# Layer 1's edge logits: the leaky bend taken apart into a linear and a positive part, and the work around it dealt out anew

## The diff under test

- The leaky bend becomes `slope*e + (1-slope)*max(e,0)`. The sum over a head of `slope*att*e` is linear, so it is computed once for each node (`xl` part) and by the attribute weights, and rides along: a row of the table has 260 columns in place of 256, and the attribute weights have four columns more. The part of `xr` is the same for all edges of a target and is left out (it falls out of the softmax).
- In a batch, half 0 is bent by ScalarE (Relu) and multiplied by GpSimd; half 1 is bent and multiplied in one instruction of VectorE. TensorE sums the attributes' four linear columns (four small matmuls), VectorE adds them to the gathered ones, into the 65th column of each head, and the reduction takes 65 columns.
- GpSimd makes all four one-hot tiles of a batch (VectorE's half is gone), and its loop begins with the multiplication.
- TensorE's loop has its sums for half 0 ahead of the spreading of the maxima and those for half 1 behind it; turning the one-hots comes ahead of turning the logits of half 0, no longer behind. ScalarE's loop begins with its copies of the turned one-hots, then the bend; the weighing comes last.
- In `l1_nodes` GpSimd multiplies `xl` by the slope times `att`, VectorE reduces it, and the store of the table waits for that.

```diff
@@ Gather
+        for k in range(BATCH):                      # was BATCH // 2
             ins = eng.tensor_scalar(at(self.onehot[b], k, P), self.net.columns[:, :], self.column(b, self.placed.near, k),
                                     None, ALU.is_equal)
         ins.then_inc(self.hot_ready, 1)
-    def hot_half(self, eng, q, i, b):
...
@@ gat_edges, vector
-            ends = (add(0), (4, fall), add(1), late) if UNITS > 1 else (late, hot, (4, fall), add(0), add(1))
+            ends = (add(0), (4, fall), (3, lambda q, i, b: logits.take_linear(dve, q, i, b)),
+                    (3, lambda q, i, b: logits.reduce(dve, q, b, 0)), add(1), late) if UNITS > 1 else (late, hot, (4, fall), add(0), add(1))
             if UNITS > 1:
-                skewed(dve, hot, *units[:UNITS], (4, raise_first), early, *units[UNITS:], (4, raise_second), middle, *ends)
+                skewed(dve, *units[:UNITS], (4, raise_first), early, *units[UNITS:], (4, raise_second), middle, *ends)
@@ gat_edges, tensor
-            skewed(pe, *([(3, turn_logits(1))] if UNITS > 1 else []), (4, add), (1, lambda q, i, b: logits.blocks(pe, q)), (3, spread),
-                   (1, lambda q, i, b: logits.tensor(pe, q, i, b)), (2, turn_logits(0)),
-                   *([(2, turn_logits(1))] if UNITS == 1 else []), (0, turn))
+            if UNITS > 1:
+                skewed(pe, (3, turn_logits(1)), (4, add), (1, lambda q, i, b: logits.blocks(pe, q)),
+                       (1, lambda q, i, b: logits.tensor(pe, q, i, b, 0)), (2, lambda q, i, b: logits.linear(pe, q, i, b)), (3, spread),
+                       (1, lambda q, i, b: logits.tensor(pe, q, i, b, 1)), (0, turn), (2, turn_logits(0)))
...
@@ gat_edges, scalar
-            skewed(act, (3, shrinks), (3, weigh), (0, turn), (4, flush))
+            if logits.bends:
+                skewed(act, (0, turn), (1, lambda q, i, b: logits.bend(act, q)), (4, flush), (2, shrinks), (2, weigh))
+            else:
+                skewed(act, (3, shrinks), (3, weigh), (0, turn), (4, flush))
@@ L1Logits
     def gather(self, pool):
-        skewed(pool, (0, lambda q, i, b: self.g.hot_tiles(pool, q, i, b, self.pool_tick)), (0, lambda q, i, b: self.g.gather_batch(pool, q, b)),
-               (2, lambda q, i, b: self.multiply(pool, q)))
+        skewed(pool, (2, lambda q, i, b: self.multiply(pool, q)), (0, lambda q, i, b: self.g.hot_tiles(pool, q, i, b, self.pool_tick)),
+               (0, lambda q, i, b: self.g.gather_batch(pool, q, b)))
...
+    def linear(self, pe, q, i, b):
+        pe.wait_ge(self.lin_taken, q + 1)
+        for m in range(BATCH):
+            ins = pe.matmul(at(self.ps_lin, m, L1_H), at(self.attrT[b], m, P), self.we_parts[:, D:L1_ROW], start=True, stop=True)
+        ins.then_inc(self.lin_summed, 1)
...
-    def bend(self, dve, q, k):
-        e = self.e[k][:, :]
-        dve.wait_ge(self.x_read, q * TWO + TWO + k + 1)
-        dve.scalar_tensor_tensor(e, e, self.SLOPE, e, ALU.mult, ALU.max).then_inc(self.bent, 1)
+    def take_linear(self, dve, q, i, b):
+        dve.wait_ge(self.lin_summed, q + 1)
+        dve.sem_inc(self.g.rec_free, 1)
+        dve.tensor_tensor(self.by_head(self.terms[:, :], L1_C + 1)[:, :, :, L1_C], tiled(self.ps_lin, L1_H),
+                          tiled(self.g.rows[b][:, :], L1_ROW)[:, :, D:L1_ROW], ALU.add).then_inc(self.lin_taken, 1)
...
+    def bend(self, act, q):
+        act.wait_ge(self.x_read, q * TWO + TWO + 1)
+        act.activation(self.e[0][:, :], self.e[0][:, :], ACT.Relu).then_inc(self.bent, 1)
...
     def multiply(self, pool, q):
-        pool.wait_ge(self.bent, q * TWO + TWO)
+        pool.wait_ge(self.bent, q + 1)
         pool.sem_inc(self.pool_tick, 1)
-        for k in range(TWO):
-            e = tiled(self.e[k][:, :], D)
-            pool.tensor_tensor(e, e, self.att[:, :].unsqueeze(1).to_broadcast([P, 2, D]), ALU.mult).then_inc(self.times_att, 1)
+        pool.tensor_tensor(self.term(0), self.by_head(self.e[0][:, :], L1_C), self.weights(), ALU.mult).then_inc(self.times_att, 1)
+
+    def bend_and_multiply(self, dve, q):
+        dve.wait_ge(self.x_read, q * TWO + TWO + 2)
+        dve.scalar_tensor_tensor(self.term(1), self.by_head(self.e[1][:, :], L1_C), 0.0, self.weights(), ALU.max, ALU.mult).then_inc(self.own_times_att, 1)
+
+    def reduce(self, dve, q, b, k):
+        if k == 0:
+            dve.wait_ge(self.lin_taken, q + 2)
+        dve.wait_ge(self.own_times_att if k else self.times_att, q + 1)
+        dve.tensor_reduce(at(self.logit[b], k, 8), self.terms_of(k).rearrange("p (h c) -> p h c", c=L1_C + 1), AX.X, ALU.add)\
+            .then_inc(self.logit_ready, 1)
...
@@ l1_nodes
             for i in range(NI):
                 sp.wait_ge(xl_ready, (i + 1) * UN)
-                sp.dma_start(node_rows(table, i * UN, UN), tiled(at(xl, i, UN * D), D)).then_inc(stored, 16)
+                sp.wait_ge(lin_kept, i + 1)
+                sp.dma_start(node_rows(table, i * UN, UN), tiled(at(xl, i, UN * L1_ROW), L1_ROW)).then_inc(stored, 16)
...
+            def keep_linear(t, i, k):
+                if k == UN - 1:
+                    dve.wait_ge(multiplied, i + 1)
+                    dve.tensor_reduce(tiled(at(xl, i, UN * L1_ROW), L1_ROW)[:, :, D:L1_ROW],
+                                      product[:, :].rearrange("p (n h c) -> p n h c", h=H, c=C), AX.X, ALU.add).then_inc(lin_kept, 1)
...
-            def bend(t, i, k):
-                dve.wait_ge(e_step, 3 * t + 1)
-                dve.scalar_tensor_tensor(e[k][:, :], e[k][:, :], L1Logits.SLOPE, e[k][:, :], ALU.mult, ALU.max).then_inc(e_step, 1)
-
             def attend(t, i, k):
-                dve.wait_ge(e_step, 3 * t + 2)
-                dve.tensor_tensor(e[k][:, :], e[k][:, :], att[:, :], ALU.mult).then_inc(e_step, 1)
+                dve.wait_ge(e_step, 2 * t + 1)
+                dve.scalar_tensor_tensor(e[k][:, :], e[k][:, :], 0.0, above[:, :], ALU.max, ALU.mult).then_inc(e_step, 1)
...
```

More of the change, by code:

```diff
@@ L3195, in gat_edges @@
         dve_tick = s.sem("dve_tick")
-        logits = logits_of(s, g, ps_x, nodehot, logit, logit_ready, nodehot_ready)
+        logits = logits_of(s, g, ps_x, ps_tops[:, 2 * KH:3 * KH], nodehot, logit, logit_ready, nodehot_ready)
         block = ctx.enter_context(nc.Block())
@@ L3343, in spread @@
                 ins.then_inc(spread_top, 1)
-            skewed(pe, *([(3, turn_logits(1))] if UNITS > 1 else []), (4, add), (1, lambda q, i, b: logits.blocks(pe, q)), (3, spread),
-                   (1, lambda q, i, b: logits.tensor(pe, q, i, b)), (2, turn_logits(0)),
-                   *([(2, turn_logits(1))] if UNITS == 1 else []), (0, turn))
+            if UNITS > 1:
[3 more added lines that the diff above has]
+            else:
+                skewed(pe, (4, add), (1, lambda q, i, b: logits.blocks(pe, q)), (3, spread), (1, lambda q, i, b: logits.tensor(pe, q, i, b)),
+                       (2, turn_logits(0)), (2, turn_logits(1)), (0, turn))
         @block.scalar
@@ L3407, with __init__ @@
     by_pair = True
-    def __init__(self, net, xr, att, s, g, ps_x, nodehot, logit, logit_ready, nodehot_ready):
-        self.net, self.xr, self.att, self.g = net, xr, att, g
+    bends = True
+    def __init__(self, net, xr, above, we, s, g, ps_x, ps_lin, nodehot, logit, logit_ready, nodehot_ready):
+        self.net, self.xr, self.above, self.we, self.g, self.ps_lin = net, xr, above, we, g, ps_lin
         self.ps_x, self.nodehot, self.logit, self.logit_ready, self.nodehot_ready = ps_x, nodehot, logit, logit_ready, nodehot_ready
-        self.we = s.sb("we", [16, D])
-        self.we_part = [s.sb(f"we_part{n}", [16, D], BF16) for n in range(3)]
-        self.we_parts = s.sb("we_parts", [P, D], BF16)
+        self.we_part = [s.sb(f"we_part{n}", [16, L1_ROW], BF16) for n in range(3)]
+        self.we_parts = s.sb("we_parts", [P, L1_ROW], BF16)
         self.attrT = [s.sb(f"attrT{b}", [P, BATCH * P], BF16) for b in range(RING)]
         self.e = [s.sb(f"e{k}", [P, 2 * D]) for k in range(TWO)]
-        self.loaded = s.sem("we_loaded")
+        self.terms = s.sb("terms", [P, BATCH * L1_ROW])
+        self.lin_summed = s.sem("lin_summed")
+        self.lin_taken = s.sem("lin_taken")
         self.split_step = s.sem("split_step")
@@ L3444, in hot @@
     def hot(self, dve, q, i, b):
-        self.g.hot_half(dve, q, i, b)
+        pass
     def start_vector(self, dve):
@@ L3466, in blocks, with tensor @@
         self.block = [block_of(pe, self.g.placed, q * TWO + k) for k in range(TWO)]
[L3468 to L3472, removed]
-        for k in range(TWO):
[L3474 to L3480, removed]
+    def tensor(self, pe, q, i, b, k):
+        if k == 0:
+            pe.wait_ge(self.attr_loaded[b], i * 16 + 16)
+            pe.wait_ge(self.nodehot_ready, q + 2)
+            pe.sem_inc(self.tick, 1)
+        n = q * TWO + k
+        pe.wait_ge(self.x_read, n + 1)
+        for m in range(2):
+            out = self.ps_x[:, k, m * D:(m + 1) * D]
```

(87 more changed lines are left out.)

56 lines of the change are left out of this document (34 added, 22 removed).

## What the kernel has to compute

```python
# node rows: xl = x @ W_l + b_l, xr = x @ W_r + b_r, 256 columns = 4 heads x 64
e     = xl[src] + xr[dst] + edge_attr_16 @ W_e          # [edges, 4, 64]
logit = (leaky_relu(e, 0.2) * att).sum(-1)              # [edges, 4]
alpha = softmax of logit over the edges of one dst, a self loop (mean attributes) among them
out   = segment_sum(alpha * xl[src], dst)
```

## The kernel as it stood

| what | value |
|---|---|
| time, median of 3 (lowest to highest) | 7269.36 us (7264.66 to 7287.95) |
| the profiled execution's own time | 7275.76 us |
| its span in the profile | 7274.1 us |
| busy in the span | TensorE 5129.2, VectorE 4329.0, ScalarE 2791.0, GpSimd 3021.9 us |
| joins of layer 1's edges (L3488), first to last start | 2960.0 to 4031.7 us |
| the same copy of 128x512 by ScalarE (L3362), mean | 591 ns |
| 2800 to 2960 us (mostly the node stage), busy | TensorE 108.47, VectorE 104.75, ScalarE 19.84, GpSimd 7.26 us |

### Its profile

One profiled execution on the slowest core, in us unless ns is written; L12 is line 12 of the kernel. 1 busy time (PEld: TensorE's weight loads), 2 busy tenths in 40 slices (PEclk: granted clock), 3 DMA queues, 4 the chain that ended last, 5 costly groups with the idle time before them and its releaser, 6 DMA issues. The chain is left out here.

```text
span 7274.1 us, 120332 instructions
## 1 busy us (share of the span) xinstructions
PE 5129.2 (71%) x25522; PEld 3830.7 (53%) x25587; DVE 4329.0 (60%) x13262; ACT 2791.0 (38%) x8055; POOL 3021.9 (42%) x3493
## 2 busy tenths in 40 slices
PE   3232377777734747788888389969999995777686
PEld 2222255555523524566666366655647774556475
DVE  4234666656526747799999777764433335666622
ACT  0000155555521133477676211113623333566522
POOL 4665155555443630688888122213310003555321
PEclk9999688888866967899999699989999997788788
DMA  6411133333334752222223155554520003444444
GB/s 212 151 43 34 46 91 90 91 90 92 77 75 116 223 130 71 65 67 68 69 67 67 53 175 180 182 160 122 157 71 9 13 4 92 112 119 123 79 147 126
DMA packets 843341, 719.85 MB, mean 99 GB/s; under 512 B 405662, under 2 KB 749252, under 8 KB 842661
## 3 DMA queue, kind: packets, MB, share of 16 engines
q1 hardware_dynamic: 596280, 372.06, 18.4%
q0 software_dynamic: 120064, 280.26, 14.4%
q10 hardware_dynamic: 126828, 65.67, 3.1%
HBM read 521.19 MB, written 201.60 MB: 99 GB/s over the span
## 5 line engine op out<-in xcount | busy, mean ns | idle before, releaser
L1064 POOL DMA_INDIRECT l3e_rows<-table,l3e_idx x440 | 428.2, 973 | 951.9 <-DVE l3e_idx L1086 603.4
L1064 POOL DMA_INDIRECT l0e_rows<-table,l0e_idx x440 | 426.6, 970 | 593.9 <-DVE l0e_idx L1086 456.6
L1064 POOL DMA_INDIRECT l1e_rows<-table,l1e_idx x440 | 430.5, 978 | 121.2 <-issue 121.2
L3379 ACT ACTIVATE l1e_weighted<-l1e_rows,l1e_power 128x64 f32<-128x64 f32 x1760 | 463.0, 334 | 16.7 <-ACT l1e_power L3370 9.3
L1344 PE MATMUL l0e_ps_w<-l0e_wf,l0e_hidT 128*128 128x256 f32 x1760 | 455.5, 417 | 0.0
L1344 PEld LDWEIGHTS l0e_ps_w<-l0e_wf,l0e_hidT 128*128 128x128 f32 x1760 | 358.9, 210 | 160.6 <-issue 107.2
L762 PE MATMUL l0n_cell_ps<-l0n_cell_hot,l0n_cell_before 128*128 128x175 bf16 x390 | 133.5, 342 | 419.0 <-issue 241.6
L834 POOL DMA_INDIRECT records_by_src<-l0n_rec_src,l0n_pos_at_src x390 | 376.6, 966 | 119.1 <-issue 113.4
L3334 PE MATMUL l3e_ps_s<-l3e_weighted,l3e_onehot 128*128 128x257 f32 x880 | 299.7, 497 | 129.7 <-ACT l3e_weighted L3381 67.1
L3320 PE MATMUL l1e_ps_row<-net_ident,l1e_logit 128*128 128x128 f32 x1760 | 277.0, 280 | 130.4 <-DVE l1e_logit L3515 129.4
L1335 PE MATMUL l0e_ps_h<-l0e_rbfT,l0e_wf 64*128 64x512 f32 x440 | 162.0, 798 | 276.0 <-ACT l0e_rbfT L1371 239.7
(11 more groups left out here) (837 smaller groups left out, 15326.2 us busy)
## 6 DMA issues: line engine op xcount, KB each, us to landing
counts<-l1f_total ACTq DMA_DIRECT2D x272, 128.0 KB
l1fg_w_in<-in_L_ffn_W SPq DMA_DIRECT2D x32, 1024.0 KB
l1fg_w_out<-in_L_ffn_W SPq DMA_DIRECT2D x32, 1024.0 KB
records_by_dst<-l0n_blank_dst SPq DMA_DIRECT2D x5, 6512.0 KB
l3e_rec<-records_by_dst SPq DMA_DIRECT2D x110, 296.0 KB
l2d_counts<-counts SPq DMA_DIRECT2D x208, 128.0 KB
l2d_counts<-counts POOLq DMA_DIRECT2D x192, 128.0 KB
l3fg_w_in<-in_L_ffn_w SPq DMA_DIRECT2D x16, 1024.0 KB
```

Source lines behind the costliest of these rows:

```text
L1064: pool.indirect_dma_start(at(self.rows[b], k, self.width), None, self.table, bass.IndirectOffsetOnAxis(self.idx[b][:, k:k + 1], 0)).then_i ...
L3379: act.activation(out[:, h, 0:each], g.rows[b][:, lo:lo + each], ACT.Copy, scale=power[b][:, m * heads + h:m * heads + h + 1])
```

## Timing with the edit

Run time went up by 3.0%.

The kernel became slower: 7480.82 us (median of 8 runs, 7462.44 to 7509.52) against 7267.01 us (median of 8, 7239.61 to 7290.5) on the same chip. The ratio is 1.0295, 95% interval 1.027 to 1.032. The medians differ by 213.8 us. The profiled execution took 7508.38 us, with a span of 7506.6 us (before: 7275.76 and 7274.1 us).

A forecast was written before the change was run, and what follows sets the result against it. The prediction took a ring of waits over two turns to bound the edges at 9.6 us a turn. Edges gaining 18 us and about 6 us added gave -12, set to -15: 7254 us, range 7220 to 7295.

The forecast's parts named there:

- a ring of waits between the engines: Edge loop: ScalarE, GpSimd, TensorE and VectorE waiting on each other take 19.2 us over two turns, edges gaining 18 us.
- the rival named beside it: Edge loop: GpSimd's one-hots before turning the logits, 20.1 us for two turns, edges lose 32 us; slower given 0.25.
- VectorE 0.92 us less, 8.25 us a turn.: Edge loop: VectorE loses two bends and its one-hot half, gains a fused instruction and a small addition, from 9.17 us.
- GpSimd's floor: Edge loop: GpSimd's 8.1 us of work and 1.1 us of gaps make about 9.3 us a turn the floor.
- 7.4 us, no limit by its sum: Edge loop: ScalarE's work goes from 6.8 to 7.4 us a turn, which was not expected to limit it.
- The node stage costs 6 us more: Node stage: weights prepared ahead and the table's last store behind a multiplication and a reduction add about 6 us.
- The other side: Whole kernel slower: turns of 10.05 us in the edge stage, ending at 7307 us; slower given 0.25.

## Looking back

### Why the prediction was wrong

The prediction was 7254 us, 13 below the measured 7267 of before; the kernel took 7480.82. The step that failed is the edge stage: a ring of waits between the engines was to give turns of 9.6 us and a gain of 18 us; the rival named beside it had 10.05 us and a loss of 32 us. The turn took 11.55 us and the stage lost 189.9. Of this, 91 us went when ScalarE's loop was moved by twenty idle instructions; the other 99 us, 0.9 us in each turn, are only in part explained.

**The main cause, nearly half of the edge stage's loss and not in the prediction at all: ScalarE's edge loop came to fetch its instructions anew in every round of five batches.** The profile's row of instruction loads went from 110 packets to 209; at the rounds' ends ScalarE stood 3.0 to 3.6 us with nothing to wait for, and in the round looked at 1.01 and 0.36 us more between instructions. TensorE had its input late and idled (busy 0.74 of 3 us), and its granted clock fell from 1.00 to 0.50. The last turn of a round took 17.02 us, the others 9.4 to 10.7. With the loop merely moved, by twenty idle increments ahead of it, the loads were gone, the edge stage went from 1261.6 to 1170.6 us, and the kernel's loss from 213.8 to 107.0 us. With ten instructions taken out of the loop instead the stage took 1150.4 us, 111 us less. For the loop of 267 instructions it is the place that decides: it was loaded each round in one place and not twenty instructions further on. Nor is length alone enough: in the kernel before, loops of 259 and of 269 instructions in places somewhat earlier were not loaded either. The shortened loop of 257 lies six instructions earlier, so that run does not part length from place. The Trainium skill, "Runtime: NRT & Kernel Launch", section "Instruction fetch mechanics", says that most engines hold two blocks of 256 instructions and that a taken branch to a target outside them forces a fetch before execution goes on. By that figure, as an estimate, a loop of 267 fits two such blocks or touches three, depending on where it begins, and these runs agree with that in kind; where the blocks' borders lie in this program no run shows, and the packets in the trace are of 8 KB, where the page has blocks of 16 KiB.

**"VectorE 0.92 us less, 8.25 us a turn."** This term failed. The new instructions cost what was said (0.69, 0.19 us), but with the loop shortened VectorE was busy 9.1 us a turn, against 9.17 before. GpSimd's multiplication of half 0 now runs over VectorE's small update of the maxima. That instruction took 0.22 us before; in the changed kernel it takes 0.65 in the mean and with the loop shortened 0.86, and in both, wherever it began beside the multiplication, it ended 0.02 us behind that one's end. The Trainium skill, "SBUF — State Buffer", section "SBUF: two separate sides", says that a GpSimd instruction that reads SBUF and a VectorE instruction with two SBUF inputs share a port pair by an exclusive lock, held for the whole instruction of whichever starts first. The traces agree: in the node stage an instruction of 0.41 us took 3.13 beside one of GpSimd's of 2.89 us. What this costs the edge stage is not shown: with the loop shortened and TensorE turning the logits ahead of the one-hots, the small instruction took 0.55 us and VectorE was busy 8.7 us a turn, and the stage was as long as with 9.1 (1150.9 and 1150.4 us). VectorE's sum does not set the turn.

**"A ring through ScalarE's weighing, copies and bend, GpSimd, TensorE's turning of the one-hots and only then of the logits: 9.6 us a turn."** Half of this step fell. With the loop shortened, turning the logits first, which takes the one-hots out of the ring, changed nothing (1150.9 against 1150.4 us), and giving VectorE two one-hots back made the stage 24.6 us longer. The bend on ScalarE is the other half: with it on VectorE a turn went from 10.53 to 10.18 us, 38 us over the stage. As ScalarE bends between its copies and the next weighing, GpSimd gets half 0 late: with the loop shortened it stood 124.4 of 800 us ahead of its multiplication for the bend (before 34.7), and VectorE then waited 76.2 us in front of the maxima (1.4 before). That the place of the bend is what cost the 38 us is likely but not shown, as the same edit took the small update of the maxima out from under the multiplication (0.86 to 0.25 us), and GpSimd's wait fell only from 1.6 to 1.1 us a turn. GpSimd's floor, put at 9.3 us (its two terms, 8.1 and 1.1, make 9.2), was not reached in any of these runs. "7.4 us, no limit by its sum" looked at ScalarE's sum alone, not at its place in the order.

**What stays open.** With the loads gone and the bend on VectorE, a turn takes 10.18 us against 9.81 before, about 40 us in all. VectorE's wait there is still ahead of the maxima, 0.7 us a turn, for TensorE's rows, though the trace puts the end of those matmuls up to 1.8 us earlier (with the loop shortened alone mostly 1.3 to 1.7). The profile models matmul ends, so it does not say what released VectorE. It is not the split of TensorE's sums around the spreading of the maxima: without the split a turn took 11.30 us.

**"The node stage costs 6 us more", by a store that waits and weights made ahead.** The direction was right and the size was not: 22.7 us. From the load of its weights to the last `xl` it grew from 114.5 to 128.5 us. VectorE, which was taken not to bound it, went from 99.06 to 113.22 us of busy time, though it lost its 25 bends: five multiplications by GpSimd hold it about 2.7 us each, 13.6 together, and five reductions of 1.47 us came new. From the last `xl` to the first join it went from 30.5 to 39.2 us, as the table's last store waits for a multiplication of 2.89 us and a reduction.

**The other side**, a slower kernel, was given a chance of 0.25 and named as a turn of 10.05 us by the same ring, +32 us. Its size was too small even for the turn without loads (10.5 us), and its cause, the one-hots turned ahead of the logits, was worth nothing there.

### What to carry to other kernels

When a change touches the instruction count of an engine's loop of some hundreds of instructions (267 here), or anything ahead of that loop, compare the instruction queue's packets before and after, and look for idle time put down to "issue" between the last and first instruction of the body; a few idle instructions ahead of the loop test it. Work moved to an engine that has time in its sum may still lengthen the turn by the place that it takes in that engine's order, as the bend on ScalarE seems to have done. Before GpSimd gets a long multiplication of SBUF operands, look at which VectorE instruction with two SBUF operands it will run over: here up to nearly its whole duration was added to that one (2.7 us by 2.89), however small it was.

### What the runs showed of the hardware that was not expected

- A loop of 269 instructions ran without loads and one of 267, elsewhere, with five packets a round; moving that loop by 20 instructions ended them and shortened the edge stage by 91 us over its 22 rounds.
- In the rounds with a 3.3 us stop of ScalarE the last turn was 5.7 us longer (17.02 against the mean of 11.32 in the same place of the moved loop); TensorE idled behind the stop and went on at 0.50 of its clock. The next turn gave 1.1 us back (9.37 against 10.51).
- A VectorE instruction on four elements a partition took 222 ns, and up to 968 in the changed kernel when it began beside a multiplication of GpSimd's, always ending about 0.02 us behind it.
- A maximum with 0 of 128x512 f32 in place took VectorE 427 ns (median of 110) where its two-input instructions on as many elements took 682 to 692.
